# A decoder layer on one core: four changes of order in the state-space and attention loop, and another split of dBu between VectorE and GpSimd

### Which function is being tuned?

```python
def attention(x):                       # q, k, v, o: _bitlinear
    attn = jnp.einsum('bhsd,bhtd->bhst', q, k) / sqrt(D)
    attn = softmax(jnp.where(causal, attn, NEG_INF))
    return _bitlinear(jnp.einsum('bhst,bhtd->bhsd', attn, v), w_o)

def ssm(hidden, z):                     # u = silu(conv(in_proj(hidden)))
    delta = softplus(dt_proj(dt_lo) + dt_proj_b)
    for t:                              # all 16 states
        state = state * exp(delta_t * A) + (delta_t * u_t) * B_t
        y_t = sum_n(state * C_t)
    return (y + D * u) * silu(z)
```

### Which lines change?

GpSimd computes its dBu two steps ahead instead of one, and that of the next turn's step 0 in step 14 instead of 15. The last part of the softplus on GpSimd moves from steps 5 to 9 to steps 4 to 6, the middle part on ScalarE from steps 2 to 5 to steps 2 and 3, behind the copy of y. The copy of du moves from the turn's end to step 14, ahead of that step's exponentials of the attention. On TensorE the accumulation of a step comes behind its scores (and behind the old turn's last values). VectorE's dBu are those of steps 1, 5, 8, 10, 11, 13, 14, 15 instead of the odd steps. The diff:

```diff
-DVE_DBU = [1, 3, 5, 7, 9, 11, 13, 15]
+DVE_DBU = [1, 5, 8, 10, 11, 13, 14, 15]
...
-DELTA_STEP = [5, 6, 7, 8, 9]
+DELTA_STEP = [4, 4, 5, 6, 6]
+SOFT_STEP = {2: [0, 1], 3: [2, 3]}
...
                 for n in range(NST):
-                    if n + 1 in POOL_DBU:
-                        drive(it, n + 1, c)
-                    if n == NST - 1 and not last:
+                    if (n + 2) % NST in POOL_DBU and n + 2 < NST:
+                        drive(it, n + 2, c)
+                    if n == NST - 2 and not last:
                         pool.wait_ge(du_done, it + 2)
                         drive(it + 1, 0, 1 - c)
                     if n >= 1:
                         times_C(it, n - 1)
-                    if n in DELTA_STEP:
-                        softplus_end((it + 1) % TURNS, 1 - c, it + 2, DELTA_STEP.index(n))
+                    for part in range(5):
+                        if DELTA_STEP[part] == n:
+                            softplus_end((it + 1) % TURNS, 1 - c, it + 2, part)
                 times_C(it, NST - 1)
...
-                    if DT_STEP < n < DT_STEP + 5:
-                        softplus_mid((it + 1) % NG, it + 2, (it + 1) % 2, n - DT_STEP - 1)
                     if n == LAG - 1 and not first:
                         y_home(it - 1)
+                    for part in SOFT_STEP.get(n, []):
+                        softplus_mid((it + 1) % NG, it + 2, (it + 1) % 2, part)
+                    if n == NST - 2:
+                        act.wait_ge(du_done, it + 2)
+                        act.wait_ge(dBu_dve, it * NDV + 2 * NDV)
+                        apart(act, act_steps)
+                        nc.scalar.activation(ps_du[:], du[:, (it + 1) % 2], ACT.Copy).then_inc(dup_done, 1)
...
-                act.wait_ge(du_done, it + 2)
-                act.wait_ge(dBu_dve, it * NDV + 2 * NDV)
-                apart(act, act_steps)
-                nc.scalar.activation(ps_du[:], du[:, (it + 1) % 2], ACT.Copy).then_inc(dup_done, 1)
...
                 for n in range(NST):
 
+                    if n == 0 and not first:
+                        for i in range(16 - VALUE_LAG, 16):
+                            values(it - 1, i)
+                    for m in MAX_STEP[n]:
+                        scores(it, m)
                     if n >= LAG:
                         accumulate(it, n - LAG)
                     elif not first:
                         accumulate(it - 1, NST + n - LAG)
-                    if n == 0 and not first:
-                        for i in range(16 - VALUE_LAG, 16):
-                            values(it - 1, i)
                     if n == LAG + 1:
                         pe.wait_ge(Du_done, it + 1)
                         mm(ps_y[:], identF[:], pT[:, 2], start=False, stop=False, skip_group_check=True)
-                    for m in MAX_STEP[n]:
-                        scores(it, m)
```

### What did one profiled run look like?

One profiled execution on the slowest core, in us unless ns is written; L12 is line 12 of the kernel. 1 busy time (PEld: TensorE's weight loads), 2 busy tenths in 40 slices (PEclk: granted clock), 3 DMA queues, 4 the chain that ended last, 5 costly groups with the idle time before them and its releaser, 6 DMA issues.

```text
span 1384.0 us, 24707 instructions
## 1 busy us (share of the span) xinstructions
PE 1016.3 (73%) x5712; PEld 615.6 (44%) x5713; DVE 917.1 (66%) x1589; ACT 635.3 (46%) x1131; POOL 685.2 (50%) x561
## 2 busy tenths in 40 slices
PE   2584978887887888788788878745530399999970
PEld 1231545544553454355445535524420266666640
DVE  4996876787678777767876786776767343434336
ACT  3565555554655555455546545534448322222210
POOL 0003877886787788678777877600018311111110
PEclk9687899999999999999999999977655699999995
DMA  9903767766676677577667756354243323232319
GB/s 339 332 17 97 223 197 223 226 189 201 220 226 182 203 231 213 176 224 224 195 201 229 220 175 212 111 208 164 106 141 153 122 76 91 76 91 76 91 56 361
DMA packets 139640, 245.56 MB, mean 177 GB/s; under 512 B 15536, under 2 KB 40624, under 8 KB 139616
## 3 DMA queue, kind: packets, MB, share of 16 engines
q1 hardware_dynamic: 131632, 222.46, 51.3%
q0 software_dynamic: 5680, 18.65, 3.6%
q10 hardware_dynamic: 2304, 4.20, 0.8%
HBM read 203.49 MB, written 41.75 MB: 177 GB/s over the span
## 4 chain that ended last, share of the span: by engine, by line
PE 48%; DVE 21%; issue 17%; ACT 6%; DMA 3%; DVEq 1%; SPq 1%; ACTq 1%; POOL 1%; POOLq 0%
PE bank L1013 9%; PE bank L1056 8%; PE bank L1231 5%; DVE h L1387 5%; PE bank L1213 5%; PE bank L1214 5%; DVE mx L1406 5%; PE bank L1041 2%; PE bank L1044 2%; PE bank L995 2%; DMA o_r<-pair_y 1%; DVE f_cv L1320 1%; PE bank L1201 1%; PE bank L1028 1%; ACT vf L788 1%
## 5 line engine op out<-in xcount | busy, mean ns | idle before, releaser
L568 POOL TENSOR_TENSOR hC<-h,Cs 128x512 f32<-128x512 f32 x256 | 333.7, 1312 | 156.2 <-DVE h L1387 151.4
L1387 DVE TENSOR_TENSOR_SCAN h<-bank,dBu 128x512 f32<-128x512 f32 x256 | 307.8, 1212 | 39.4 <-POOL dBu L561 39.4
L1013 PE MATMUL bank<-hC,identF 128*128 128x512 f32 x512 | 285.9, 640 | 32.3 <-ACT uy L749 32.3
L761 ACT ACTIVATE bank<-delta,negA 128x512 f32 (+1 forms) x256 | 176.5, 689 | 266.0 <-DVE h L1387 262.1
L1056 PEld LDWEIGHTS bank<-vf,pT 128*128 128x128 f32 x1280 | 169.1, 191 | 8.9 <-issue 7.6
L805 ACT ACTIVATE pT<-bank,cqk 128x512 f32<-128x512 f32 (+3 forms) x256 | 133.0, 526 | 85.3 <-PE bank L1044 80.4
L561 POOL TENSOR_TENSOR dBu<-du,Bs 128x512 f32<-128x512 f32 x128 | 162.2, 1267 | 19.0 <-DMA Bs<-bc_rows 10.7
L1056 PE MATMUL bank<-vf,pT 128*128 128x33 f32 x1280 | 166.3, 264 | 0.0
L621 POOL DMA_INDIRECT pair_y<-e_y,ids x39 | 37.4, 959 | 222.3 <-DVE e_y L1621 216.6
L1369 DVE TENSOR_TENSOR dBu<-bank,Bs 128x512 f32<-128x512 f32 x128 | 86.6, 676 | 91.7 <-ACT bank L809 87.8
L1406 DVE TENSOR_REDUCE mx<-bank 128x1 f32<-128x128 f32 (+3 forms) x256 | 113.1, 483 | 48.5 <-PE bank L1030 48.3
(11 more groups left out here) (226 smaller groups left out, 1749.9 us busy)
## 6 DMA issues: line engine op xcount, KB each, us to landing
Bs<-bc_rows SPq DMA_DIRECT2D x256, 256.0 KB, 3.9
Cs<-bc_rows SPq DMA_DIRECT2D x256, 256.0 KB, 3.8
slots_x<-zeros SPq DMA_DIRECT2D x1, 10023.0 KB, 37.6
e_x<-slots_x SPq DMA_DIRECT2D x39, 257.0 KB, 3.2
q_st<-q_parts SPq DMA_DIRECT2D x64, 128.0 KB, 3.6
k_st<-k_parts SPq DMA_DIRECT2D x64, 128.0 KB, 3.9
o_r<-pair_y SPq DMA_DIRECT2D x16, 512.0 KB, 9.9
wg<-in_wg_t SPq DMA_DIRECT2D x8, 704.0 KB, 10.0
```

Source lines behind the costliest of these rows:

```text
L568: nc.gpsimd.tensor_tensor(hC[:, n % NHC], h[:, n % NH], Cs[n % NCC][:], ALU.mult).then_inc(hC_done, 1)
L761: nc.scalar.activation(ps_dA[(n + 2) % NDA][:], delta[:, nx % 2], ACT.Exp, scale=negA[:, nx % NG, (n + 2) % NST:(n + 2) % NST + 1]).then_i ...
L1013: mm(ps_y[:], identF[:], hC[:, n % NHC], start=n == 0, stop=n == NST - 1, skip_group_check=True).then_inc(y_acc, 1)
L1387: v.tensor_tensor_scan(h[:, n % NH], ps_dA[n % NDA][:], dBu[:, n % NDB], 0.0, ALU.mult, ALU.add).then_inc(scan_done, 1)
```

### How fast was the old version?

| | kernel before |
|---|---|
| time, median of three | 1388.79 us |
| profiled execution | 1385.98 us, span 1384.0 us |
| copy of du, first and last start | 176.3 and 891.6 us, 16 times |
| TensorE (PE) busy | 1016.3 us, 73% |
| VectorE (DVE) busy | 917.1 us, 66% |
| GpSimd (POOL) busy | 685.2 us, 50% |
| ScalarE (ACT) busy | 635.3 us, 46% |
| idle of VectorE before its dBu (line 1369) | 91.7 us, 87.8 of it ended by the copy of du (line 809) |

### Faster or slower?

New time over old: 0.9715, so faster.

The changed kernel took 1349.87 us, the median of four runs (1347.88 to 1352.93), against 1389.61 us before: a ratio of 0.9715, interval 0.9692 to 0.9739, or 39.7 us. The forecast was 1322 us with a range of 1285 to 1362.

A forecast was written before the change was run, and what follows sets the result against it. No engine was full; the path ran through VectorE and its hand-overs with TensorE, then TensorE, then the copy of du. Savings of 1.3, 1.8 and 1.4 us, 4.5 a turn, times 15 is 68 us: 1322 us, range 1285 to 1362.

The forecast's parts named there:

- The wait for the copy is mostly not path: Turn's end: VectorE idles 5.87 us before dBu of step 1; moving the copy of du removes that, not all path.
- The turn's end, 1.3 us: With values and scores ahead of the 1.10 us accumulation, the first maximum starts near 606.3 instead of 607.64: 1.3 us.
- The scores of step 3 behind the copy of y, 1.8 us: Step 3's maximum waits 1.83 us for scores behind an accumulation; scores first and y before the softplus removes it: 1.8 us.
- Two dBu fewer on VectorE, 1.4 us a turn: Before the maxima are complete, two of VectorE's four early dBu go to GpSimd, 2 x 0.69 us: 1.4 us.
- The earlier softplus is off the path: The softplus, moved earlier because the new copy of du needs its result, was called off the path.
- What gives back is GpSimd: Early half: GpSimd's 24 us of work in some 22 us, lag mostly hidden; slower (0.04) if waits exceed 4.5 us a turn.

### Why was the prediction right in its range and too high in its sum?

**The main cause.** Two of the five parts make the gain: the copy of du at step 14 instead of the turn's end, and TensorE's scores and last values ahead of its accumulation. These two alone, put into the kernel before, gave 1329.06 us, a ratio of 0.9571 (0.9552 to 0.9589), 61 us. The whole change gave 39.7 us, because the other parts took 21 back: with VectorE's odd-step dBu put back the changed kernel was 9.4 us faster, with the softplus put back on ScalarE and GpSimd 12.0 us faster. If the parts simply add, nothing is left for GpSimd's dBu two steps ahead; no run shows that they do, and neither that part nor TensorE's order was run alone.

In what follows the early phase of a turn runs from its first maximum of the scores to the cast of the maxima, the late phase from there to the next turn's first maximum. The half clock is time at a granted clock of 0.50 (1.2 GHz of TensorE's 2.4), and an undisturbed phase has none of it. Lengths are from one profiled run of each kernel.

**The wait for the copy is mostly not path: right.** The idle time of VectorE that the copy of du ended, 5.9 us a turn and 87.8 us in all, shrank to almost nothing; waits for loads of B took part of its place. The copy's move alone, in the kernel before, gave 10 us, since the next maximum then waits for TensorE's scores. Beside the other moves it is worth more: with the copy alone put back the changed kernel took 29 us longer.

**The turn's end, 1.3 us: right in mechanism and size.** The forecast let the first maximum start 1.3 us earlier, once the copy is done and the scores stand ahead of an accumulation of 1.10 us. With the two moves alone the undisturbed late phase went from 26.28 to 24.97 us, by 1.31 us. In the changed kernel it was 25.32 us, but the mean 26.48 us.

**The scores of step 3 behind the copy of y, 1.8 us: right, with some luck in the size.** A maximum of step 3 waited 1.83 us for scores behind an accumulation that waited for the copy of y; scores first and y ahead of the softplus were to remove it. The wait is gone. With the two moves alone the early phase fell by 3.05 us, from 21.50 to 18.45. About 1.4 us of this is a price of the half clock that wasn't in the forecast: in a run with the copy's move alone, a turn whose half clock fell elsewhere had an early phase of 20.1 us, a wait of 1.19 us in step 3 in place of 1.83, and none in step 4 in place of 0.70. The order itself is worth the other 1.7 us. The forecast also counted TensorE's order and the copy of y ahead of the softplus as needed together. Either is enough: the early phase took 18.45 us with TensorE's order and y still behind the softplus, and 18.4 us with y ahead and TensorE's order put back.

**Two dBu fewer on VectorE, 1.4 us a turn: the step that failed.** VectorE's early phase did lose two operations of 0.68 us. But GpSimd, with these two and the earlier softplus, was mostly at work when VectorE reached `parts`, a subtraction of two operands in SBUF, which then took 1.63 us instead of 0.67. In the undisturbed early phases of the changed kernel in which `parts` was stretched, the phase mostly took 18.80 us; in the two in which it wasn't, 17.84 and 17.90; with VectorE's odd-step dBu put back, 18.41. So in the early phase the two dBu saved 0.6 us without the stretch and lost 0.4 us with it. A whole turn gained nothing where `parts` escaped, because then the cast of the maxima and the small subtraction behind it, also of two operands in SBUF, met GpSimd's operations: they took 2.1 us together instead of 1.1, and the late phase 26.5 us instead of 25.3 (turns without half clock in a run with the loads of C issued a step later). The rest of the 1.4 us was no path either: VectorE waited for TensorE's scores instead (2.8 us in an undisturbed early phase with the softplus put back, 0.2 us with the odd-step dBu put back). Of the 9.4 us that putting the dBu back gave, most came in the late phase with less half clock (its mean fell from 26.48 to 25.75 us), and why is open.

Whichever engine came second waited: in the changed kernel VectorE's `parts` of 1.64 us began inside a dBu of GpSimd, and GpSimd's hC behind it took 1.71 us instead of 1.27. In the kernel before `parts` came first and kept its 0.67 us, and GpSimd's hC, which had just waited 0.81 us for a scan, took 1.63 us. The Trainium skill, "GPSIMD Engine Reference", section 1 (Specifications), says that GpSimd's interfaces to SBUF are shared with VectorE and contended by VectorE's instructions with two SBUF inputs or in a two-port mode. The trace agrees: `parts`, with two SBUF operands, went from 669 to 1399 ns on the average, and dBu and the scans, which read one operand from PSUM, didn't change (676 and 1212 before, 676 and 1210 ns after). In the late phase `parts_b`, a like subtraction, went from 0.66 to 1.42 us; what that costs is not shown. The small subtraction behind the cast had met GpSimd in the kernel before too, at 1.19 us in every turn.

**The earlier softplus is off the path: wrong.** With it put back on both engines the kernel was 12.0 us faster. `parts` then took 0.69 us, and the mean early phase 17.88 us instead of 18.72: 0.84 of the 1.08 us by which the mean turn became shorter. In the late phase the cast and the subtraction still took 2.1 us together, and an undisturbed one 25.93 us against 24.97 with the two moves alone, where they took 1.5 us. Moved to steps 4 to 6, GpSimd's softplus shifts what GpSimd has in hand when VectorE reaches `parts`. The two halves of the softplus must also move together: with ScalarE's half alone put back the kernel took 1399.4 us, slower than before, since GpSimd waited up to 2.7 us for it in step 4 and TensorE then 1.8 us for GpSimd's hC.

**What gives back is GpSimd: right in the engine, wrong in the way.** The forecast looked for scans that wait for GpSimd's dBu and for hC that comes late. Scans waited 3.9 us in all in the changed kernel (39.4 before), and TensorE waited for hC 10.7 us, its weight loads included (3.6 before). It was VectorE's operations that stretched.

**What wasn't in the forecast: where the half clock falls.** In the kernel before 3.4 us of every turn ran at a granted clock of 0.50, all in the early phase. In the changed kernel 2.9 of 3.7 us a turn fell into the late phase, where TensorE's matmuls make up some 70% of the chain that ends last. A mean turn took 45.21 us and an undisturbed one 44.12; 1.1 us times 15 turns is about 16 us, an upper bound, because late phases with a stretched subtraction are 1.2 us longer without half clock too. With extra matmuls that held the clock at 1.00 the late phase was 25.4 us in 13 of 14 turns, but the early phase grew by 0.84 us and the time stayed at 1350.13 us. The Trainium skill, "TensorE: Matmul & The Clock Gate", Part 1, says that the clock is gated down by default and that activity releases it. The trace agrees so far: the clock fell behind 2.2 us in which TensorE waited for y in the kernel before, and behind an idle stretch of 1.8 us in a changed turn of 48.73 us. But a changed turn with four idle stretches of 1.2 to 1.6 us kept its clock at 1.00. Why one turn was hit and the next not is open.

**The waits for loads of B and C are probably not the cause.** They are the largest new waits of VectorE and GpSimd, 134.9 us in all from 185 to 795 us. With the loads of C issued a step later they fell to 110.5 us, and most undisturbed turns stayed at 44.1 us.

In sum: the forecast was 4.5 us a turn (1.3, 1.8 and 1.4), 68 us, and the mean turn became 2.56 us shorter (47.77 to 45.21). The first two terms came out, and with the half clock's price in the early phase the two moves alone gave 4.2 us a turn. The third term was mostly a loss, the softplus that was called free cost time, and the half clock in the late phase took more. That the range held the time is partly luck, because these errors have opposite signs.

### What carries over to other kernels?

Before moving elementwise work from VectorE to GpSimd because VectorE is on the path, look at which of VectorE's operations in that stretch read two operands from SBUF; two dBu of 0.68 us saved there brought a loss, because one neighbour was stretched by 1.0 us. A wait of 5.9 us a turn that ends on one line needn't be worth 5.9 us: ask what the engine would wait for next, and move both together (10 us for the copy alone, 61 with TensorE's order). And when a change has several parts, run the smallest set of them: the two that the profile's waits name were better by 21 us than all five.

### What did the runs show of the hardware that I had not expected?

An operation of VectorE with two operands in SBUF waited for the operation of GpSimd that had begun before it: `parts`, 0.67 us, took 1.64 us when GpSimd's 1.27 us had begun 0.17 us earlier, and a subtraction of 128x16 numbers, 0.17 us by itself, took 1.19 us when GpSimd's operation had begun 0.1 us earlier. So the order in which the two meet decides which of them pays.

What a stretch at half TensorE clock costs depends on where it falls: 3.4 us of it cost 1.4 us in the early phase of the kernel before (21.5 us instead of 20.1), nothing in the late phase of the kernel with the copy's move alone (25.82 us with and without), and 1.1 us in the late phase of the changed kernel with the softplus put back (27.0 instead of 25.93). Two stretches of 10 us in the changed kernel lie in late phases of 30.9 us; late phases with the same stretched subtraction and no half clock took 26.5 us in the run with the loads of C a step later, so the 10 us cost about 4.4.
